# Two cross-attention and FFN layers on eight cores: the head of layer 0 with its first loads in halves over two queues

### What does this kernel compute?

```python
x = x + xattn0(layernorm(x), ctx_768, Wq, Wk, Wv, Wo, bo)   # 16 heads of 64, 77 keys, context width 96
x = x + ffn0(layernorm(x), ...)                            # routed experts and a shared one
x = x + xattn1(layernorm(x), ctx_768, ...)
x = x + ffn1(layernorm(x), ...)                            # self-attention, then 8 gated experts

def xattn(x, context, Wq, Wk, Wv, Wo, bo):
    q, k, v = split_heads(x @ Wq), split_heads(context @ Wk), split_heads(context @ Wv)
    attn = softmax(einsum('bhid,bhjd->bhij', q, k) * 64 ** -0.5)
    return merge_heads(einsum('bhij,bhjd->bhid', attn, v)) @ Wo + bo
```

### What was edited?

The loads of Wk and x are cut in halves, as Wq's was; the halves of Wq and the first two batches of x are issued on ACT's queue, the rest stays on SP's. The transposed context goes to bank 7 instead of 5. The transposes of layer 0's Wq and Wk are laid out in banks 0 to 3 anew (QK_BANK), and the two sets of keys 0 and 1 to banks 0 and 6. The second halves of both weights are transposed after keys 0 and 1; the transposes and splits of batches 2 and 3 are moved into slot 0, ahead of keys 4 on PE and ACT and behind the first maxima on DVE, and keys 5 wait for them.

```diff
-KEYS_AT = (2, 0, 4, 6, 4, 6, 0, 4)
+KEYS_AT = (0, 6, 4, 0, 4, 6, 0, 4)
+QK_BANK = (((0, 2), (1, 3)), ((0, 1), (2, 3)))
 # SP's queue
             sp.dma_start(ident[:], a["ident"]).then_inc(LD["ident"], 16)
-            sp.dma_start(raw[0:CD, 1], a["L0_xattn_Wk"]).then_inc(RAW[1]["loaded"], 16)
-            sp.dma_start(raw[:, 0, 0:BANK], a["L0_xattn_Wq"][:, 0:BANK]).then_inc(LD["wq0"], 16)
+            sp.dma_start(raw[0:CD, 1, 0:BANK], a["L0_xattn_Wk"][:, 0:BANK]).then_inc(LD["wk0"], 16)
             sp.dma_start(ctx_raw[:], a["ctx_768"].rearrange("b k d -> k b d")).then_inc(LD["ctx"], 16)
-            sp.dma_start(by_batch(x[:], NB), a["x"].rearrange("b t d -> t b d")).then_inc(LD["x"], 16)
-            sp.dma_start(raw[:, 0, BANK:], a["L0_xattn_Wq"][:, BANK:]).then_inc(RAW[0]["loaded"], 16)
+            sp.dma_start(raw[0:CD, 1, BANK:], a["L0_xattn_Wk"][:, BANK:]).then_inc(RAW[1]["loaded"], 16)
+            sp.dma_start(by_batch(xb(PAIR, PAIR), PAIR), a["x"][PAIR:].rearrange("b t d -> t b d")).then_inc(LD["x1"], 16)
 # PE: context_T writes bank 7 for 5; weights_qk_T writes QK_BANK[L][s][c // 4]
                 if k == 0:
+                    tokens_T(0, 1)
                     for p in (4, 5):
+                        if p == 5:
+                            pe.wait_ge(X[0]["xnT_lo"], 2)
                         pe.wait_ge(K["kp_lo"], p - 1)
                         keys(0, p, KEYS_AT[p])
...
-            weights_qk_T(0, 1)
+            weights_qk_T(0, 1, 0)
             weights_qk_T(0, 0, 0)
             context_T()
             fused(0, 0, 4)
-
-            pe.wait_ge(C["ctxT_lo"], 1)
             fused(0, 1, 5)
+            keys(0, 0, KEYS_AT[0])
+            keys(0, 1, KEYS_AT[1])
+            weights_qk_T(0, 1, 1)
             weights_qk_T(0, 0, 1)
-            tokens_T(0, 0)
-
-            pe.wait_ge(K["wkT_sb"], 2)
-            keys(0, 0, KEYS_AT[0])
-            tokens_T(0, 1)
-            pe.wait_ge(K["wqT_sb"], 2)
-            keys(0, 1, KEYS_AT[1])
             pe.wait_ge(K["f_lo"], 2)
             keys(0, 2, KEYS_AT[2])
-            pe.wait_ge(X[0]["xnT_lo"], 2)
+            pe.wait_ge(K["kp_lo"], 2)
+            tokens_T(0, 0)
             keys(0, 3, KEYS_AT[3])
-            pe.wait_ge(K["kp_lo"], 2)
             for q in (2, 3):
                 fused(0, q, q)
 # ACT
             def x0_before(k):
+                if k == 0:
+                    tokens_hi(0, 1)
...
+            act.dma_start(raw[:, 0, 0:BANK], a["L0_xattn_Wq"][:, 0:BANK]).then_inc(LD["wq0"], 16)
+            act.dma_start(by_batch(xb(0, PAIR), PAIR), a["x"][0:PAIR].rearrange("b t d -> t b d")).then_inc(LD["x"], 16)
+            act.dma_start(raw[:, 0, BANK:], a["L0_xattn_Wq"][:, BANK:]).then_inc(RAW[0]["loaded"], 16)
             queries_T(0, 0)
             act.wait_ge(C["ctxT_psum"], 1)
-            S_.copy(cT_h[:], bank(5, CD, KW)).then_inc(C["ctxT_hi"], 1)
+            S_.copy(cT_h[:], bank(7, CD, KW)).then_inc(C["ctxT_hi"], 1)
             for q in range(2):
                 fused(0, q, 4 + q)
-            queries_T(0, 1)
-            tokens_hi(0, 0)
             for p in range(4):
                 keys(0, p, KEYS_AT[p])
-                if p == 0:
-                    tokens_hi(0, 1)
+                if p == 1:
+                    queries_T(0, 1)
+                if p == 2:
+                    tokens_hi(0, 0)
 # DVE: keys_T takes one half at a time; x0_fill
                 if k == 0:
+                    tokens_lo(0, 1)
                     for p in (4, 5):
                         keys_lo(0, p, KEYS_AT[p])
...
-            keys_T(0)
-            for pr in range(NPAIR):
-                moments(0, pr, (LD["x"], 16))
+            keys_T(0, 0)
             dve.wait_ge(C["ctxT_hi"], 1)
-            V.tensor_tensor(cT_l[:], bank(5, CD, KW), cT_h[:].bitcast(F32), ALU.subtract).then_inc(C["ctxT_lo"], 1)
-            for pr in range(NPAIR):
-                normalise(0, pr)
-                fused_lo(0, pr, 4 + pr)
-            tokens_lo(0, 0)
-            for p in range(4):
-                keys_lo(0, p, KEYS_AT[p])
-                if p == 0:
-                    tokens_lo(0, 1)
+            V.tensor_tensor(cT_l[:], bank(7, CD, KW), cT_h[:].bitcast(F32), ALU.subtract).then_inc(C["ctxT_lo"], 1)
+            moments(0, 0, (LD["x"], 16))
+            fused_lo(0, 0, 4)
+            normalise(0, 0)
+            fused_lo(0, 1, 5)
+            keys_T(0, 1)
+            keys_lo(0, 0, KEYS_AT[0])
+            keys_lo(0, 1, KEYS_AT[1])
+            moments(0, 1, (LD["x1"], 16))
+            keys_lo(0, 2, KEYS_AT[2])
+            tokens_lo(0, 0)
+            keys_lo(0, 3, KEYS_AT[3])
+            normalise(0, 1)
             for q in (2, 3):
                 fused_lo(0, q, q)
```

More of the change, by code:

```diff
@@ L255, in by_batch @@
             return t.rearrange("p (b d) -> p b d", b=n)
-        LD = sems("ld_", "x ident wq0 ctx wo0 wo1 up dn small0 small1")
+        LD = sems("ld_", "x x1 ident wq0 wk0 ctx wo0 wo1 up dn small0 small1")
         RAW = [sems(f"raw{s}_", "loaded hi lo") for s in range(3)]
@@ L390, in context_T @@
                 for b in range(NB):
-                    last = T.transpose(bank(5, CD, NK, b * NK), ctx_raw[:, b], ident[0:NK, 0:NK])
+                    last = T.transpose(bank(7, CD, NK, b * NK), ctx_raw[:, b], ident[0:NK, 0:NK])
                 last.then_inc(C["ctxT_psum"], 1)
@@ L411, in weights_qk_T @@
                         if half == 0:
-                            pe.wait_ge(LD["wq0"], 16)
+                            pe.wait_ge((LD["wq0"], LD["wk0"])[s], 16)
                         else:
                             pe.wait_ge(RAW[s]["loaded"], 16 * (L + 1))
-                    last = T.transpose(bank(2 * s + c // 4, P, rows, c % 4 * rows), raw[0:rows, s, c * P:(c + 1) * P], ident[0:rows, 0:rows])
+                    last = T.transpose(bank(QK_BANK[L][s][c // 4], P, rows, c % 4 * rows), raw[0:rows, s, c * P:(c + 1) * P], ident[0:rows, 0:rows])
                     if c % 4 == 3:
@@ L1054, in queries_T @@
                 act.wait_ge(K["wqT_psum"], 2 * L + q + 1)
-                S_.copy(wqT[:, q * BANK:(q + 1) * BANK], bank(q, P, BANK)).then_inc(K["wqT_sb"], 1)
+                S_.copy(wqT[:, q * BANK:(q + 1) * BANK], bank(QK_BANK[L][0][q], P, BANK)).then_inc(K["wqT_sb"], 1)
             def fused(L, q, b):
@@ L1438, in slot, with keys_T @@
                 fill(k, False)
[L1440 to L1443, removed]
+            def keys_T(L, q):
+                dve.wait_ge(K["wkT_psum"], 2 * L + q + 1)
+                V.tensor_copy(wkT[:, q * 4 * CD:(q + 1) * 4 * CD], bank(QK_BANK[L][1][q], P, 4 * CD)).then_inc(K["wkT_sb"], 1)
             def fused_lo(L, q, b):
@@ L1478, in x0_fill @@
                     normalise(1, 0)
-                    keys_T(1)
+                    for q in range(2):
+                        keys_T(1, q)
             def f0_tokens_lo(pr):
```

### What did one profiled run look like?

One profiled execution on the slowest core, in us unless ns is written; L12 is line 12 of the kernel. 1 busy time (PEld: TensorE's weight loads), 2 busy tenths in 40 slices (PEclk: granted clock), 3 DMA queues, 4 the chain that ended last, 5 costly groups with the idle time before them and its releaser, 6 DMA issues.

```text
span 234.5 us, 3910 instructions; the slowest of 8 cores (231.6 to 234.5 us)
## 1 busy us (share of the span) xinstructions
PE 212.4 (91%) x1385; PEld 170.2 (73%) x1385; DVE 172.1 (73%) x341; ACT 127.6 (54%) x243; POOL 91.0 (39%) x108
## 2 busy tenths in 40 slices
PE   4779999999999789699988899969899899999995
PEld 1568967789888568344655788949778898877774
DVE  0276988777848999453448797793868997999773
ACT  2227767654716646452234755544157779977750
POOL 0021632453301755144032866565330805863310
PEclk9759999999999979755599999997999999999999
DMA  6897530000220000000004323113300000000001
GB/s 108 212 257 160 162 91 0 4 4 0 91 91 0 1 3 0 0 1 0 0 5 82 106 89 92 56 36 91 89 4 0 0 3 0 0 3 0 1 0 45
DMA packets 15223, 11.07 MB, mean 47 GB/s; under 512 B 3539, under 2 KB 13325, under 8 KB 15205
## 3 DMA queue, kind: packets, MB, share of 16 engines
q1 hardware_dynamic: 15205, 10.83, 17.9%
HBM read 10.57 MB, written 0.26 MB: 46 GB/s over the span
## 4 chain that ended last, share of the span: by engine, by line
PE 64%; DVE 22%; issue 4%; DMA 4%; ACT 3%; POOL 1%; SPq 1%; ACTq 0%
PE banks L72 13%; PE banks L73 11%; PE banks L74 11%; PE banks L533 6%; PE banks L503 5%; PE banks L485 4%; DMA x<-in_x 4%; PE banks L427 3%; DVE kp_l L1452 3%; PE banks L680 2%; DVE x_mx L1393 2%; DVE x_prob L1400 2%; PE banks L906 1%; DVE x_rs L1406 1%; PE banks L595 1%
## 5 line engine op out<-in xcount | busy, mean ns | idle before, releaser
L1826 POOL TENSOR_TENSOR x_prob<-x_prob,x_ri 128x308 f32<-128x308 f32 x32 | 21.9, 705 | 33.8 <-DVE x_ri L1408 33.8
L1694 DVE TENSOR_TENSOR f_hl<-f_h,f_hh 128x512 fp32r<-128x512 f32 x32 | 30.2, 954 | 3.1 <-ACT f_hh L1269 2.6
L1262 ACT ACTIVATE f_h<-banks,f_cols 128x256 f32<-128x256 f32 (+1 forms) x48 | 24.4, 543 | 10.6 <-PE banks L74 10.2
L1819 POOL TENSOR_TENSOR f_w_l<-raw,f_w_h 128x512 fp32r<-128x512 f32 x16 | 21.5, 1344 | 12.7 <-ACT f_w_h L1044 12.7
L72 PE MATMUL banks<-f_hh,f_w_h 128*128 128x256 f32 (+1 forms) x58 | 23.0, 397 | 0.6 <-DVE f_hl L1694 0.6
L1078 ACT COPY x_pT<-banks 77x512 f32<-77x512 f32 x32 | 17.0, 582 | 7.2 <-PE banks L485 7.1
L73 PE MATMUL banks<-f_hl,f_w_h 128*128 128x256 f32 (+1 forms) x58 | 20.9, 361 | 0.0
L74 PE MATMUL banks<-f_hh,f_w_l 128*128 128x256 f32 (+1 forms) x58 | 20.8, 358 | 0.0
L72 PE MATMUL banks<-xh,f_w_h 128*128 128x256 f32 (+1 forms) x58 | 20.4, 352 | 0.3 <-issue 0.3
L73 PE MATMUL banks<-xl,f_w_h 128*128 128x256 f32 (+1 forms) x58 | 19.8, 342 | 0.0
L74 PE MATMUL banks<-xh,f_w_l 128*128 128x256 f32 (+1 forms) x58 | 19.6, 339 | 0.0
(11 more groups left out here) (232 smaller groups left out, 534.3 us busy)
## 6 DMA issues: line engine op xcount, KB each, us to landing
raw<-in_L_ffn_W SPq DMA_DIRECT2D x8, 512.0 KB, 3.7
wo<-in_L_xattn_Wo SPq DMA_DIRECT2D x2, 512.0 KB, 7.6
raw<-in_L_xattn_Wk SPq DMA_DIRECT2D x2, 384.0 KB, 5.6
raw<-in_L_xattn_Wv SPq DMA_DIRECT2D x2, 384.0 KB, 6.9
raw<-in_L_xattn_Wq SPq DMA_DIRECT2D x2, 256.0 KB, 7.7
f_h<-in_L_ffn_up_w SPq DMA_DIRECT2D x1, 512.0 KB, 8.9
f_h<-in_L_ffn_down_w SPq DMA_DIRECT2D x1, 512.0 KB, 5.4
raw<-in_L_xattn_Wq SPq DMA_DIRECT2D x1, 512.0 KB, 5.6
```

The lines of the kernel that those rows point to most:

```text
L1262: last = S_.activation(h1[:, s % RING1, hs], bank(s % 2, P, hs.stop - hs.start, hs.start), ACT.Relu, bias=cols[:, c:c + 1])
L1694: V.tensor_tensor(hl1[:, b], h1[:, b], hh1[:, b].bitcast(F32), ALU.subtract).then_inc(M["h_lo"], 1)
L1819: G.tensor_tensor(lo[0:rows, ws], raw[0:rows, s, piece * BANK:(piece + 1) * BANK], hi[0:rows, ws].bitcast(F32), ALU.subtract).then_inc(RAW ...
L1826: G.tensor_tensor(prob[:, j % 3, hs], prob[:, j % 3, hs], ri[:, j % 2, hs].unsqueeze(2).broadcast_to([P, HALF, NK]), ALU.mult).then_inc(X[ ...
```

### How fast was the old version?

| | us |
|---|---|
| median time of three runs | 236.25 |
| lowest | 236.17 |
| span of the profiled execution, slowest core | 234.5 |
| spans of the eight cores in it | 231.6 to 234.5 |
| mean granted TensorE clock of core 0 | 0.920 |

### Did it help?

The kernel now needs 2.4% more time.

| | before | after |
|---|---|---|
| median time, us | 236.21 | 241.89 |
| lowest of four runs, us | 235.72 | 240.00 |
| ratio to before | | 1.0244 (95% interval 1.0192 to 1.0296) |
| span of the slowest core in the profiled execution, us | 234.5 | 239.0 |

What follows compares the result with a forecast made beforehand. The prediction took the start to be bound by one transfer, the load of x (8.92 us of waits), with PE nearly full behind the head. 5.5 - 1.7 - 1.3 = 2.5 us gained gave 233.8 us, range 231.4 to 235.9.

Steps and rivals of the forecast that it cites:

- The gain at the first key products: At the kernel's start: key products from about 11 us, 5.5 us sooner than 16.52.
- halved weights on two queues: At the start: weight transposes about 1 us sooner than 7.73, first fused group done and split by about 10.8.
- The head ahead of the first maxima: Second weight halves between first keys and their low parts, plus second pair's moments and normalisation: about 1.7 us given back.
- The wait in the first slot: In slot 0, key pair 5 waits for the second pair's low part: about 1.3 us lost before the sums.
- The clock: PE's clock, at half for the fused group, recovers some us earlier and saves 2 us more.
- late loads of x: At the start: more packets delay x's first half to about 11; about 238.5 us; slower by over 2% given 0.03.
- a difference at the head reaches the end nearly unchanged: Behind the head: the 2.5 us left should pass through to the end, as PE is nearly full there.

### Why was the prediction wrong?

The forecast was 2.5 us faster; the kernel is 5.7 us slower, 241.9 against 236.2. The main cause is the wait that the change puts into the first attention slot. The low part of the second pair of batches is subtracted behind the first softmax maxima, and a key product in the middle of the slot waits for it. PE idles 1.3 us there in every core, and in five of eight its clock falls to half behind the wait, where matmuls start 0.26 us apart instead of 0.14. With that one subtraction of 0.4 us put ahead of the maxima, and nothing else moved, the kernel took 238.05 us, ratio 1.0094 instead of 1.0244: 3.5 of the 5.7 us.

Point by point, in means of the eight cores. Four moments mark the way: ACT's first copy of a key product out of PSUM (the first key eviction), DVE's first softmax maxima, and the softmax sums of the first and of the second item (first and second sums).

- **The gain at the first key products was taken as 5.5 us and was 2.5 us** (first key eviction at 17.5 before, 15.0 after). This is the first step that failed, in size. The prediction read one core, whose first key product at 16.5 us is 0.9 us later than the mean of the eight (15.6), and forecast 11.0, where the mean came out at 13.1. It expected halved weights on two queues to bring the first weight transposes, and with them the first fused group, forward by 1 us. The group starts at 9.6 us before and 9.7 after. Wq's half does land sooner (4.7 us, where it was 7.5), but Wk's half lands at 6.5, where the whole of Wk landed at 6.2, and PE takes the context's transposes ahead of the group; they start at 9.0 us, where they started at 8.8. The rest is the way from the group to the key product: from 9.1 us in the core that the prediction read, 1 us sooner, the forecast leaves 2.9 us for the group, its eviction and its low part, and they take 3.4 (9.7 to 13.1 us). Issuing the context first, on top of the earlier low part, moved the group from 10.1 to 11.0 us, because the weight half then came late. The Trainium skill, "DMA: Bandwidth & Descriptors", section "Issuing engines are not separate DMA queues", says that transfers started from several engines run on the same DMA engines and interleave, so that only issue time is saved. The trace agrees: the second half of x lands at 10.7 us, where x in one transfer landed at 10.6, though three loads went to the other queue. With the new loads alone the kernel took 236.89 us against 235.88; that kernel still transposes all of Wk at the start, and waits for its second half until 9.7 us.

- **The head ahead of the first maxima was to give back 1.7 us and gave back 3.3** (first key eviction to first maxima: 6.4 before, 9.7 after). This step was mis-sized by half. Two things are in it. First, the key products were moved into a stretch at half clock and the clock did not return sooner: the first key matmul at full pace comes at 18.9 us before and 18.8 after, in the mean of the cores. So 10 to 15 of the first key matmuls start 0.26 us apart, where it was 4 to 11, and so do the transposes of the second weight halves. Second, DVE stands idle for 3.1 us until those transposes are done, and then takes the second pair's moments and normalisation in the stretch where it ends the chain. With the two moved into the idle time, on top of the earlier low part, the kernel took 237.11 us (ratio 1.0038), and the stretch fell from 9.9 to 9.3 us. The change had also put the normalisation behind the start of a 1.29 us subtraction on GpSimd: the first of its two operations takes 1.2 us there in all eight cores, until GpSimd is done, where it took 0.35 us in the idle time, with GpSimd idle too. The rest of the stretch, some 3 us more than before, fits PE at half clock and a fuller PE, but no run changed that, and it stays open.

- **The wait in the first slot was seen and sized nearly right, at 1.3 us for 1.5 measured.** First maxima to first sums goes from 3.0 us to 4.6 or more. With this part of the change alone on the kernel before, it is 4.6 in every core, and that kernel is 1.3% slower (239.5 us) without any half-clock stretch behind the wait.

- **The clock was put on the wrong side.** The prediction counted a return of the clock as a chance to gain 2 us and did not ask what a new idle time on PE does to it. First maxima to second sums takes 9.7 us in the three cores without the half-clock stretch and 11.2 to 12.6 in the five with it. With eight matmuls of no use in the wait no core has it, all take 9.7 us, and the kernel takes 239.0 us (ratio 1.0139 instead of 1.0244). So the clock is about 2.5 us of the loss, a term that the prediction put at nothing. The Trainium skill, "TensorE: Matmul & The Clock Gate", section "HAM oscillation — how this bites in real kernels", tells of a kernel whose waits between groups of matmuls let the clock fall, so that every group starts at half rate. The trace agrees in kind, and the filler shows the idle time as the cause: it changes nothing else, and the half clock is gone from all eight cores. The idle time does not always bring the half clock, as it was 1.29 us in the three cores without it too.

- **The strongest way to be slower was named as late loads of x.** It did not happen: in the slowest core the first half of x landed 5.1 us after its issue at 1.2 us. It gained nothing either, as DVE took it only behind the context's low part, and the first moments start at 10.6 us in the mean before and after. The price set on that case was also a slip: 3.0 us on top of 236.25 are 239.3 and not 238.5. The step that was right is that a difference at the head reaches the end nearly unchanged. From the second sums to the end a core takes 200.0 to 202.1 us before, and 200.0 to 202.2 in six of the eight after; the other two take 196, by a stage far behind (below). In the slowest core of each kernel the second sums come at 32.6 and 37.3 us, 4.7 us apart, and the spans are 4.5 us apart.

The ledger of the means up to the second sums: 2.5 us gained at the first key eviction, 3.3 lost up to the first maxima, and 2.7 lost from there (1.5 the wait, 1.2 the clock), in all 3.4 us later. The kernel's time grows by 2.3 us more than that, for two reasons that the runs show. The slowest core sets it: the one with the longest half-clock stretch (12.6 us from first maxima to second sums, where the mean is 10.9) was the slowest of the profiled execution, so the filler's 2.5 us may well exceed the mean's 1.2. And that execution took 240.8 us, where another took 243.2 with a slowest core at a mean clock of 0.901. Of the 2.2 us that stay with the low part ahead, 1.1 are in the mean of the second sums (33.2 against 32.1). In the slowest cores it is 1.7, 34.3 against 32.6 us, and the way from there to the end is as long in both (201.9 and 202.0 us), so the stages behind have no part in it.

### What carries over to other kernels?

When preparation is moved out of a head and into the main loop, look for the in-order engine that does it last and for what stands ahead of it there: a 0.4 us subtraction behind two operations of 0.8 us held PE for 1.3 us, and the clock made more of it. Work started sooner may gain little if it moves into a stretch at half clock, as the key products did here, and the gain should be read from all cores, since the slowest sets the time. Splitting loads over two queues did not move the first fused group here, as it needs three of them and only one came sooner.

### What was not expected of the hardware?

**The clock's record can begin late.** In core 6 of the kernel after, the stretch from 13 to 16 us is shown at a granted clock of 1.00, while its key matmuls start 0.26 us apart:

```profile
13.00:16.00 3.00, 2.91 (x11) 2.94 (x12) 1.09 (x3) 0.91 (x2) 0.00 (x0) 1.00 1.07 261
```

At the head of the kernel the pace of equal matmuls is the surer sign.

**One stage far from the change has two courses.** In the first FFN of core 2, the granted clock (the figure behind the five busy times) is this from 85 to 95 and from 95 to 120 us, first in the kernel before and then in the kernel after:

```profile
85.00:95.00 10.00, 8.72 (x43) 7.02 (x42) 9.52 (x25) 6.19 (x10) 5.21 (x5) 0.96 0.00 0
95.00:120.00 25.00, 23.91 (x57) 13.12 (x58) 10.10 (x23) 8.44 (x16) 6.53 (x7) 0.59 0.00 0
```

```profile
85.00:95.00 10.00, 8.87 (x35) 7.65 (x34) 6.49 (x21) 4.52 (x7) 4.18 (x5) 0.66 0.01 2
95.00:120.00 25.00, 22.65 (x91) 13.45 (x90) 16.79 (x39) 11.93 (x23) 11.61 (x14) 1.00 0.04 12
```

In the kernel before, the clock fell behind an idle time of 1.90 us and stayed at half for some 20 us, though PE was issuing nearly all the while. In the kernel after it fell sooner, came back, and stayed up behind an idle time of 1.39 us. That stage, from the last update of x in the first attention to the first maxima of the second, took 54 to 56 us in all cores before, and 49.4 and 49.5 us in cores 2 and 5 after, which is why those two are the fastest of all. The instructions are the same; what picks the course was not tried, and since not every core takes the short one, it gives the kernel nothing.
